# The experts' bias moves from GpSimd to VectorE in a recurrent two-layer kernel, with new instruction orders

**Profiler page.** How to read it: one execution, slowest core, us unless ns; L and a number is a source line. 1 busy time by engine, 2 the same in 40 slices (tenths; PEclk the granted TensorE clock), 3 DMA queues, 4 the chain that set the end, 5 groups by cost and what they waited for, 6 DMA issues and landing times.

```text
span 281.7 us, 6947 instructions
## 1 busy us (share of the span) xinstructions
PE 267.5 (95%) x1979; PEld 235.9 (84%) x1979; DVE 223.8 (79%) x830; ACT 205.9 (73%) x445; POOL 154.0 (55%) x175
## 2 busy tenths in 40 slices
PE   7999999998999999999999999999999879889992
PEld 4676776757999999999999999998898768778982
DVE  4998998997677845456544699978999978999995
ACT  3899585345556687655565578999899699899992
POOL 2100477777777777777777667672357812320320
PEclk9999999999999999999999999999999979999999
DMA  6997011135912123234333763337017171721662
GB/s 185 317 400 267 19 56 54 48 118 116 305 52 94 50 94 124 76 97 114 96 107 103 188 209 95 96 95 250 22 32 191 35 235 47 187 54 40 148 227 74
DMA packets 31397, 36.04 MB, mean 128 GB/s; under 512 B 4840, under 2 KB 24562, under 8 KB 31104
## 3 DMA queue, kind: packets, MB, share of 16 engines
q1 hardware_dynamic: 27040, 27.13, 33.8%
q0 software_dynamic: 4320, 8.47, 9.1%
HBM read 22.97 MB, written 14.12 MB: 132 GB/s over the span
## 4 chain that ended last, share of the span: by engine, by line
PE 56%; DVE 21%; ACT 14%; issue 5%; DMA 2%; SPq 1%; DVEq 0%; ACTq 0%
PE PS L617 20%; PE PS L625 9%; PE PS L588 5%; PE PS L603 3%; PE PS L558 3%; PE PS L565 2%; PE PS L542 2%; PE PS L548 2%; DVE XA L1152 2%; ACT L1984 2%; DMA X<-in_x 2%; DVE X L1560 1%; ACT L2132 1%; ACT L2022 1%; PE PS L579 1%
## 5 line engine op out<-in xcount | busy, mean ns | idle before, releaser
L2528 POOL DMA_INDIRECT yc_scratch<-YS,XS x71 | 71.3, 1004 | 34.9 <-ACT YS L2066 18.9
L617 PE MATMUL PS<-XG,XT 128*128 128x128 f32 x568 | 70.5, 276 | 0.1
L617 PEld LDWEIGHTS PS<-XG,XT 128*128 128x128 f32 x568 | 66.7, 192 | 1.2 <-issue 1.2
L1391 DVE COPY XT<-WE 128x512 f32 x71 | 30.9, 443 | 26.8 <-PE PS L617 24.2
L2503 POOL DMA_INDIRECT xs_scratch<-XA,POS x32 | 31.7, 990 | 24.8 <-issue 24.8
L2059 ACT ACTIVATE EP<-PS 128x256 f32<-128x256 f32 x71 | 27.1, 392 | 20.1 <-PE PS L617 18.1
L625 PE MATMUL PS<-WE,HHE 128*128 x284 | 40.0, 277 | 0.2 <-DVE HHE L1379 0.2
L2503 POOL DMA_INDIRECT xs_scratch<-XB,POS x32 | 31.4, 983 | 9.8 <-issue 9.1
L625 PEld LDWEIGHTS PS<-WE,HHE 128*128 128x128 f32 x284 | 35.6, 192 | 0.9 <-issue 0.8
L1379 DVE TENSOR_TENSOR HHE<-EP,PS 128x256 f32<-128x256 f32 x71 | 28.8, 412 | 3.3 <-ACT EP L2059 2.7
L2066 ACT ACTIVATE YS<-PS,XS 128x128 f32<-128x128 f32 x71 | 25.6, 368 | 4.9 <-PE PS L625 1.3
(11 more groups left out here) (231 smaller groups left out, 588.8 us busy)
## 6 DMA issues: line engine op xcount, KB each, us to landing
XS<-xs_scratch SPq DMA_DIRECT2D x71, 65.0 KB
XB<-yc_scratch SPq DMA_DIRECT2D x8, 512.0 KB, 5.5
WE<-in_we SPq DMA_DIRECT2D x1, 3072.0 KB, 13.9
S<-wf_scratch SPq DMA_DIRECT2D x7, 257.0 KB, 3.1
X<-in_x SPq DMA_DIRECT2D x7, 256.0 KB, 4.9
out<-X SPq DMA_DIRECT2D x7, 256.0 KB, 2.4
XB<-wf_scratch SPq DMA_DIRECT2D x6, 257.0 KB, 3.2
yc_scratch<-YS,XS POOLq DMA_INDIRECT x71, 2.3
```

What stands on the lines that cost most here:

```text
L617: m = e.matmul(PS[k][:, f * 128:(f + 1) * 128], WC[:, u % 4, f * 128:(f + 1) * 128], XG[:, g % 2, j * 128:(j + 1) * 128], start=True, stop ...
L1391: e.tensor_copy(WC[:, u % 4, :], WE[:, bass.ds(reg[u // 4][u % 4], 512)]).then_inc(s_wc, 1)
L2528: e.indirect_dma_start(out=yc, out_offset=bass.IndirectOffsetOnAxis(ap=XS[:, g % 4, j, 128:129].bitcast(U32), axis=0), in_=YS[:, u % 8, :] ...
```

**Timings so far.**

| what | value |
|---|---|
| median of 3 runs | 282.75 us (282.09 to 283.65) |
| profiled execution, its own time | 283.61 us |
| span in the profile | 281.7 us |
| busy: PE, DVE, ACT, POOL | 267.5, 223.8, 205.9, 154.0 us |
| mean granted TensorE clock | 0.992 of 2.4 GHz |

**Reference program.**

```python
# block 0: s = softmax attention inside a sequence; g = shared FFN + 8 routed experts, top 2 of them per row
# block 1: s = a head-weighted statistic of w = xn @ Wqkv.T, then @ Wout.T + bout
#          g = one expert per sequence, chosen from the sequence's last row:
sel = argmax(softmax(gelu(last @ Wp1 + bp1) @ Wp2 + bp2))
h = gelu(xn @ W1[sel] + b1[sel])
reasoned = h @ W2[sel] + b2[sel]
g = xn + 0.3 * (reasoned @ Wo + bo)
```

**Patch.** The function `add_bias` is the same, word for word, but it stands in VectorE's block and not in GpSimd's. VectorE's list has eight more calls, GpSimd's eight fewer. All lists have new orders. The amount of work on TensorE, ScalarE and SyncE stays as it was, with one exception that follows from the order: ScalarE loads a function table whenever the function changes.

```diff
@@ vector
+            def add_bias(c):
+
+                e.wait_ge(p_x1, c + 1)
+                e.wait_ge(d_bb[c % 2], 32 * (c // 2 + 1))
+                xn = four(XA, c).rearrange("p (b i) d -> p b i d", b=2)
+                e.tensor_tensor(xn, xn, BB[:, c % 2, :, :, :].broadcast_to([128, 2, 2, 128]), ALU.add).then_inc(s_xnb, 1)
@@ gpsimd
-            def add_bias(c):
-
-                e.wait_ge(p_x1, c + 1)
-                e.wait_ge(d_bb[c % 2], 32 * (c // 2 + 1))
-                xn = four(XA, c).rearrange("p (b i) d -> p b i d", b=2)
-                e.tensor_tensor(xn, xn, BB[:, c % 2, :, :, :].broadcast_to([128, 2, 2, 128]), ALU.add).then_inc(s_xnb, 1)
```

The end of GpSimd's list:

```diff
             scat(67)
             scat(68)
-            expand(1)
             expand(2)
             scat(69)
             scat(70)
-            add_bias(0)
-            add_bias(1)
-            add_bias(2)
             expand(3)
             expand(4)
-            add_bias(3)
-            add_bias(4)
             expand(5)
-            add_bias(5)
             expand(6)
-            add_bias(6)
             expand(7)
-            add_bias(7)
```

More of the change, by code:

```diff
@@ new lines, in _ @@
+            down_e(67, 0, s_w, 4)
+            heads(3, 4, s_ys, 66)
+            down_e(68, 7, s_ys, 67)
+            ff_up(0, 6)
+            down_e(69, 1)
+            ff_up(1, 0, s_ys, 68)
+            turn1(4, 7, s_ys, 69)
+            ff_up(2, 2, s_ot, 4)
+            ff_up(3, 6, s_h1, 1)
+            down_e(70, 1, s_ys, 70)
+            proj(4, 4, s_ctr, 4)
+            spread(4, 7)
+            turn1(5, 5)
+            spread(5, 0, s_h1, 2)
+            ff_out(0, 1, s_ys, 71)
+            ff_out(1, 1)
@@ new lines, in _ @@
+            spread(6, 4, s_w, 5)
+            spread(7, 5, s_xt1, 6)
+            ff_up(4, 7, s_ot, 5)
+            heads(4, 0, s_ot, 6)
+            proj(5, 2, s_h1, 3)
+            ff_up(5, 1, s_t, 1)
+            choose1(1, 6, s_h1, 4)
+            out1(1, 4, s_ot, 7)
+            choose2(1, 5, s_ot, 8)
+            heads(5, 7, s_h1, 5)
+            ff_out(2, 0, s_ctr, 5)
+            ff_out(3, 0)
+            ff_out(4, 2, s_w, 6)
+            spread(8, 6)
+            spread(9, 5, s_neg, 2)
@@ new lines, in _ @@
+            spread(10, 7, s_ctr, 6)
+            spread(11, 0, s_t, 2)
+            ff_out(5, 2)
+            ff_up(6, 1)
+            ff_up(7, 6, s_ot, 9)
+            ff_up(8, 5, s_ot, 10)
+            ff_up(9, 2, s_t, 3)
+            ff_out(6, 1)
+            ff_out(7, 1)
+            ff_out(8, 6)
+            ff_up(10, 5)
+            out1(2, 7, s_ot, 11)
+            turn1(6, 3, s_gs, 1)
+            ff_up(11, 2, s_h1, 10)
+            turn1(7, 5, s_h1, 11)
+            proj(6, 3)
+            ff_out(9, 6)
@@ L1891, in _ @@
             dots(3, 2)
+            choose_w(65)
+            add_results(3)
+            hidden(60, 0)
+            add_shared(3)
+            add_results(4)
+            hidden(61, 3)
+            add_shared(4)
+            weigh(2)
+            add_results(5)
+            choose_w(66)
+            gate_s(3)
+            hidden(62, 4)
+            gate_x(3)
+            hidden(63, 5)
+            stats1(3)
+            add_shared(5)
+            sel_logits(0, 7)
+            norm1(3)
+            choose_w(67)
@@ L1892, in _ @@
+            gate_s(4)
+            hidden(64, 5)
+            gate_x(4)
+            hidden(65, 6)
+            choose_w(68)
+            choose_w(69)
+            center(2, 0)
+            choose_w(70)
+            select(0)
+            hidden(66, 7)
+            stats1(4)
+            hidden(67, 5)
+            gate_s(5)
+            weigh(3)
+            gate_x(5)
+            hidden(68, 6)
+            hidden(69, 1)
+            stats1(5)
+            norm1(4)
             attn_out(3, 2)
             attention(1)
-            ff_out(0, 5)
@@ L1895, in _ @@
-            dots(4, 1)
-            weigh(4)
-            attn_out(4, 1)
-            sel_logits(1, 4)
-            dots(5, 2)
-            attn_out(5, 2)
-            center(4, 7)
-            attention(2)
-            end_s(0, 5)
-            share(3)
+            share(2)
+            center(3, 4)
+            hidden(70, 5)
+            add_bias(0)
+            norm1(5)
+            add_bias(1)
+            share(3)
+            dots(4, 7)
+            weigh(4)
+            attn_out(4, 7)
+            dots(5, 0)
@@ L1905, in _ @@
+            attn_out(5, 0)
+            attention(2)
+            ff_out(0, 1)
+            dots(6, 4)
+            attn_out(6, 4)
+            dots(7, 5)
+            attn_out(7, 5)
+            add_bias(2)
+            center(4, 0)
+            attention(3)
+            weigh(5)
+            add_results(6)
+            sel_logits(1, 5)
+            add_shared(6)
+            center(5, 7)
             select(1)
-            add_results(6)
+            add_results(7)
             share(4)
-            weigh(5)
@@ L1909, in _ @@
-            add_results(7)
-            dots(6, 2)
-            dots(7, 7)
-            add_shared(6)
-            add_shared(7)
-            attn_out(6, 2)
-            attention(3)
-            ff_out(1, 6)
-            center(5, 5)
+            share(5)
+            add_shared(7)
+            ff_out(1, 0)
+            dots(8, 6)
+            attn_out(8, 6)
+            dots(9, 5)
+            attn_out(9, 5)
+            attention(4)
+            ff_out(2, 2)
+            add_bias(3)
             gate_s(6)
@@ L1937, in _ @@
-            ff_out(3, 5)
-            ff_out(4, 0)
+            add_bias(5)
+            end_s(1, 4)
+            end_s(2, 7)
+            end_x(1)
             weigh(6)
-            sel_logits(2, 1)
-            dots(11, 3)
-            attn_out(11, 3)
-            end_s(1, 6)
+            end_x(2)
+            sel_logits(2, 5)
+            dots(11, 0)
+            attn_out(11, 0)
+            select(2)
             attention(5)
-            center(6, 4)
-            select(2)
             weigh(7)
+            center(6, 3)
```

1675 lines of the change are left out of this document (791 added, 884 removed).

**Forecast.** Bounds: TensorE's fixed work in the unit phase, then whoever holds up TensorE's and VectorE's lists. N 250.4 plus 28.0, 0.3 for `expand` and half a us gave span 279.2, 2.5 less; median 282.75 - 2.5 = 280.25, range 277.3 to 284.0.

**After the run.** The kernel now needs 0.5% less time.

The changed kernel takes 281.06 us (median of 20 runs, 279.62 to 282.68), the kernel before 282.64 us (20 runs beside it). The ratio is 0.995, with a 95% interval of 0.9929 to 0.9972. The profiled execution took 280.94 us, with a span of 279.0 us.

What follows compares the result with a forecast made beforehand.

Steps and rivals of the forecast that it cites:

- All four places: Stretched VectorE steps in the tail beside GpSimd's bias adds (L1523, L1434, L1152, L1560), 2.6, 1.0, 1.05 and 1.0 us excess.
- D: TensorE's end of `down_e(70)`; was 217.76, forecast 223.1 because calls that stood behind it now stand before it.
- R: Start of `add_results(6)` on VectorE; was 235.15, forecast 233.3, 1.8 us earlier.
- N: End of `norm1(6)` on VectorE; was 252.03, forecast 250.4, which is 17.1 us after R.
- the two weight waits: TensorE waiting for weights at `ff_up(2)` and `ff_up(3)`, ahead of D; 0.5 us allowed.
- 5.65 us of excess: VectorE time in the tail returned by taking adds off GpSimd, against 4.8 us for eight adds: 0.85 us less in all.
- the first stall: L1523 on 2 columns, 2.6 us excess; holds `attention(0)` until 225.2, so ScalarE's copies and TensorE wait.
- The clock: Granted clock of 0.62 from 228.5 to 233 us behind TensorE's pause, 1.7 us lost; next pause placed before `ff_up(6)`.
- (a): Rival, no change: the adds return all that the stalls gave, R and N stay, median near 282.3; chance 0.25.
- (b): Rival, slower: second-set weights come late before D, R 236.3, median 283.1 to 285.1; chance 0.11.
- (d): Rival against the gain: GpSimd's `expand` blocks VectorE's adds in the tail, 4.0 us more, median 284; chance 0.04.
- (c): Rival, faster by more: R not bound by the transfer, TensorE keeps its clock, median 277.9; chance 0.60 together with the forecast.

Runs made afterwards that it cites:

- run 6: Changed kernel plus eight idle GpSimd adds of 128x512, each right behind VectorE's real bias add; 285.89 us, 1.0115 to the kernel before.
- run 12: Changed kernel plus eight write-only GpSimd fills of 128x1280, each right behind VectorE's bias add; 282.86 us, 1.0038 to the kernel before.
- Run 11: Kernel before, adds still on GpSimd, but adding the bias to the first 8 columns of each tile only; 277.98 us, 0.9848.
- run 9: Kernel before in its old order, only bias adds 0 and 1 moved to VectorE; 280.96 us, 0.9954.
- run 7: Changed kernel, VectorE's adds on the first 8 columns of each tile only; 281.06 us, 0.9946 to the kernel before.
- run 10: Kernel before in its old order, only bias adds 2 to 7 moved to VectorE; 283.61 us, 1.005.
- run 1: Kernel before with all eight bias adds moved to VectorE, all other calls in the old order; 280.79 us, 0.9947.
- run 8: Changed kernel plus eight spare TensorE matmuls in the pause before `spread(8)`; 281.64 us, 0.9968 to the kernel before.
- Run 5: New orders with the adds on GpSimd, each behind the `expand` calls TensorE needs first; 284.04 us, 1.0056 to the kernel before.

**Why the prediction was right, and where it was off.**

**The stalls and their cause: right, shown.** All four places are back at their normal price. With VectorE's work the same, run 6 stretches the products again and run 12 doesn't, by what GpSimd does beside them. Run 11 shows that on the order of before it is the length of GpSimd's adds that costs. That answers to the section "Who interferes with whom" of the page "SBUF — State Buffer" of the Trainium skill: a step with two SBUF inputs meets a GpSimd step that reads SBUF and not one that only writes.

**D, R, N and the end: right.** D came at 223.64 (223.1 forecast), the two weight waits took 0.21 and 0.51 us, in all 0.72 (0.5 forecast), R at 233.35 (233.3), `select(1)` ended at 236.07 (236.0), N at 250.87 (250.4). N to the end took 28.1 us (28.0, and 0.8 allowed). The span is 279.0 (279.2).

**How the numbers became a median: the step that was mis-sized.** The sum gave a span of 279.2, which with the 1.9 us beside it is 281.1 us; measured are 281.06. But I took the whole 2.5 us from a median, although they were counted from an execution that lay 0.9 us above that median, as the text itself says. 282.75 - (2.5 - 0.9) = 281.15 would have been the number. By the same slip "faster by over 0.5%" had a chance of 0.60 when the sum, read rightly, lay at the very bound. The range held.

**How much of the excess counts: the sum was too even, and partly lucky.** I booked 5.65 us of excess as given back and 4.8 us of adds as the price. No run shows these two sums at the end of the kernel. On the order of before, run 9 removes the first stall alone and has the whole gain, and run 11, which removes all four and puts no add on VectorE, gains 2.8 us more. So there the three later stalls and the adds that replace them together make nothing, but the stalls are not shown to be free. On the new order, run 7 takes some 4 us of add time away (eight steps, 0.69 to about 0.18 us) and gains nothing. So the adds don't lie on the path of the changed kernel, and what decided was the first stall with TensorE's pause and clock behind it. That the sum came out near the measured time is in part luck. It isn't additive either: run 10 moves the last six alone and loses 0.5%, while with the first two moved as well (run 1) they cost nothing.

**The clock: half right.** The fall after the first stall is gone. I placed the next pause before `ff_up(6)`. It came before `spread(8)`, 1.20 us for `expand(4)`, because I had not followed what `share(4)` stands behind in VectorE's list. The clock fell after it in the profiled execution. How much of the gain is the clock, I did not separate, and the list of executions bears on it. Beside the experiments the kernel before ran 72 times. Without the four slowest of these, 19 executions had a mean granted clock of 0.996 or more, with a median of 281.35 us, and the other 49 had 282.86 us. Of the changed kernel's 20 executions 15 reach 0.996, with 280.74 us, and the other five have 281.18 us. So at the higher clock the two kernels lie 0.6 us apart, which is not clear of the spread, and the rest of the gain goes with the lower clock that most executions of before have and few of the changed kernel. So the fall behind the stall is a rival to the stall's own length. A run of the kernel before with its pause filled, as in run 8, would tell them apart and was not made.

**SyncE: right in the mark, too smooth on the way.** No wait for GpSimd's adds is left, and `collect(6)` is issued at 228.24 (227.8 forecast). But `expert1(5)` ahead of it still waits 3.2 us, until 227.08. The trace puts that down to VectorE's bias add, which had ended at 224.38, so it was another of its waits. The only other one in its code is for `ff_out(0)`, which has to have read the weight buffer, and whose matmuls TensorE starts at 225.55; the profile doesn't name it. `collect(6)` then follows 0.31 us behind the end of `expert1(5)`, as it does in before (0.32 us). So by these rows it waited for its turn in SyncE's queue, where the forecast had it wait for the last scatter: the mark came out close by a path that the sum did not have.

**The rivals.** (a), no change, came nearest besides the forecast, by its size and not by its mechanism, since R moved earlier by 1.8 us. Its own sum was wrong as well: results that come 5 us later, less 2.6 us of stall, put R 2.4 us later and not where it was. (b) did not happen: no wait for weights over 0.51 us in front of D. (d) was wrong: what `expand` and the last scatters add to VectorE's steps is about 1.3 us, where 1.2 stood beside `expand` before. (c) is excluded, as no execution of this kernel went below 279.62.

**The orders.** I gave the start and scores phases nothing, and that holds: runs 1 and 9 reach the same time with the orders of before. With thin adds in both, the old order (run 11) stands at 0.9848 and the new one (run 7) at 0.9946. So the new lists look some 1% slower when the adds are nearly free, though the thin adds stand on GpSimd in one and on VectorE in the other. Run 5 points the same way with full adds on GpSimd (1.0056). No run shows a merit of the new lists: the old ones take VectorE's eight adds in run 1 and are as fast. What makes the new ones slower is argued only (D 5 to 6 us later). Why the last six adds cost 0.5% alone is open. A version that has the short add without leaving work out was not tried; none of the complete kernels beats the changed one by more than its interval.

**What to carry to other kernels.**

Look for VectorE steps on a few columns that stand for microseconds, and read what GpSimd does at that moment: removing one such stall in front of TensorE's feed, and the pause and clock fall behind it, was worth as much as moving all eight adds. When a sum is made against one profiled execution, turn it into a median by that execution's own distance from its median, once, at the end. Look also at how often the granted clock falls over many executions of each kernel, since one profile shows a single case. In an in-order queue a step that waits for a transfer belongs behind every step that another engine needs soon: the same kernel took 299.37 us with GpSimd's adds in one order and 284.04 us in another.

**What was unexpected of the hardware.**

- A VectorE step on 2 columns with two inputs in SBUF (0.15 us alone) stood for 2.77 us in before and 2.80 us in run 10, beside two GpSimd adds that take 2.33 us: it ended at 224.78 and the second add at 224.76 (from the earlier trace rows), so it was not let in between the two. By the records it began at 222.01, 0.42 us ahead of the first add and while GpSimd's last scatter (221.37 to 222.34) was still running. With the thin adds it began at the same distance behind that scatter and took 0.26 us. So the order of the recorded starts doesn't tell which of two such steps has to wait. A scalar step on 2 columns (L1454) is also held by fills that only write, but only for one of them: its 1.50 us end at 227.44, and the first of the two fills (2.51 us together from 226.21) is over at about 227.46.
- The blocking goes both ways. An `expand` pair of 0.76 us took 1.22 us beside VectorE's bias add, and an idle GpSimd add of run 6, 1.27 us elsewhere in that kernel, took 1.59 beside the products.
- A similar pause of TensorE was followed by a lower granted clock in one profile and not in another: 0.62 in the earlier trace rows and 0.55 after 1.20 us of waiting in the changed kernel, but 1.00 in run 10, with TensorE busy for 3.24 of 5 us. Even the same kernel differs between executions: 49 of 68 of the kernel before have a mean granted clock below 0.996.
